# Graph attention on 6144 nodes: each node's own edge taken out of the gathered list, and the adjacency loaded as bf16

### Which function is being tuned?

```python
def _L0_gnn_ref(x, adj, W, a1, a2):        # x [6144, 512], adj [6144, 6144] int32, W [8, 512, 64]
    h = jnp.einsum('ni,hif->hnf', x, W)
    s1 = jnp.einsum('hnf,hf->hn', h, a1)
    s2 = jnp.einsum('hnf,hf->hn', h, a2)
    scores = jax.nn.leaky_relu(s1[:, :, None] + s2[:, None, :], negative_slope=0.2)
    scores = jnp.where(adj[None] > 0, scores, -9e15)
    att = jax.nn.softmax(scores, axis=-1)
    out = jnp.einsum('hnm,hmf->hnf', att, h)
    out = jnp.transpose(out, (1, 0, 2)).reshape(N, 8 * 64)
    return jax.nn.elu(out)

h = jnp.maximum(_layernorm(x, axis=-1), 0.0)
x = x + _L0_gnn_ref(h, adj, W, a1, a2)
```

### What does the change do?

Each node's own edge is dropped from the decoded list; its row is loaded from the table by itself: nine gathered chunks and one straight load (`OWN`), whose probabilities are computed once for all tiles. The adjacency loads move to GpSimd's queue and convert int32 to bf16; a row lies over four partitions, so that TensorE packs in four tiles of 32 columns; VectorE makes zeros and ones. The row stores move to the sync engine's queue. The check counts crowded words in place of the sum of the adjacency's entries.

```diff
-CHUNKS = 10
+CHUNKS = 9
+OWN = CHUNKS
+QUARTERS = 4
+BAND = P // QUARTERS
+        raw = [adj_sb[:, b, 0:N // 2].bitcast(BF16) for b in range(3)]
+        def quarter_rows(ap, t):
+            return rows(ap, t).rearrange("(g i) (q c) -> (i q) g c", g=QUARTERS, q=QUARTERS)
 # sync engine, first stage
-                if has(3):
-                    sp.wait_ge(mask_done, t - 2)
-                sp.dma_start(adj_sb[:, r % 3, :], rows(adj, t)).then_inc(adj_landed[r % 3], 16)
+                if has(1):
+                    b = (r - 1) % 3
+                    sp.wait_ge(h_copied, t)
+                    sp.dma_start(rows(table, t - 1), row_sb[:, b, :]).then_inc(row_stored[b], 16)
 # sync engine, second stage
+                    if has(2):
+                        sp.wait_ge(aggregated, t - 1)
+                    sp.dma_start(gath[(r + 1) % 3][:, OWN, 0:HF],
+                                 table[bass.ts(t + 1, P), 0:HF]).then_inc(own_landed[(r + 1) % 3], 16)
 # GpSimd, first stage (the row stores leave it)
+                    if has(3):
+                        pool.wait_ge(mask_done, t - 2)
+                    pool.dma_start(raw[r % 3].rearrange("p (g c) -> p g c", g=QUARTERS),
+                                   quarter_rows(adj, t)).then_inc(adj_landed[r % 3], 16)
 # ScalarE
-                    nc.scalar.activation(mask[:, r % 2, :], adj_sb[:, r % 3, :], ACT.Relu,
-                                         accum_out=adj_sum[:, bass.ds(t, 1)]).then_inc(mask_done, 1)
+                    nc.scalar.copy(s2_own[:, bass.ds(t - 1, 1), :], h_ps[b][:, 1:2, HALF:HALF + H])
 ...
+                    nc.scalar.copy(gath[b][:, OWN:OWN + 1, HF:ROW], own_prob[:, bass.ds(t - 1, 1), :])
 ...
-                    for c in range(MULT_DVE + 1, CHUNKS):
+                    for c in range(MULT_DVE + 1, OWN):
                         weigh((r - 1) % 3, c)
+                    act.wait_ge(own_landed[(r - 1) % 3], landed(i, r, 1, 3))
+                    weigh((r - 1) % 3, OWN)
 # VectorE, first in each node_step
+            def to_mask(t, i, r, used):
+                dve.wait_ge(adj_landed[r % 3], landed(i, r, 0, 3))
+                if used:
+                    dve.wait_ge(words_packed, t - 1)
+                nc.vector.tensor_scalar(mask[:, r % 2, :], raw[r % 3], 0.0, None, ALU.is_gt).then_inc(mask_done, 1)
 # VectorE, in decode
+                nc.vector.tensor_copy(last_key[:, bass.ds(t0, PAIR)], keys[:, :, SLOTS - 1]).then_inc(step, 1)
+                nc.vector.tensor_tensor(rest3[:].rearrange("p u s -> p (u s)"), rest[:, 2, :], high[:, 2, :],
+                                        ALU.subtract).then_inc(step, 1)
+                nc.vector.tensor_reduce(crowded[:, bass.ds(t0, PAIR)], rest3[:], AX_X, ALU.max).then_inc(step, 1)
 ...
+                for u in range(PAIR):
+                    nc.vector.tensor_scalar(others[:, u], cand[:, :, u, :], own_id[:, bass.ds(t0 + u, 1)], None,
+                                            ALU.not_equal).then_inc(step, 1)
+                nc.vector.tensor_tensor(cand0[:], cand[:].rearrange("p l u s -> p u l s"), others[:],
+                                        ALU.mult).then_inc(step, 1)
+                nc.vector.tensor_reduce(absent[:, bass.ds(t0, PAIR)], others[:].rearrange("p u l s -> p u (l s)"),
+                                        AX_X, ALU.min).then_inc(step, 1)
 # TensorE, packing
-                    nc.tensor.matmul(words_ps[b][:], ones2[:], column[:], start=True, stop=False)
-                    for j in range(SLICES):
-                        last = nc.tensor.matmul(words_ps[b][:], weigh[:, j, :], mask[:, b, j * WORDS:(j + 1) * WORDS],
-                                                start=False, stop=(j == SLICES - 1))
+                    for g in range(QUARTERS):
+                        band = slice(g * BAND, (g + 1) * BAND)
+                        nc.tensor.matmul(words_ps[b][band, :], ones_b[:], column[:], start=True, stop=False)
+                    for k in range(STEPS):
+                        for g in range(QUARTERS):
+                            band = slice(g * BAND, (g + 1) * BAND)
+                            at = g * QUARTER + k * WORDS
+                            last = nc.tensor.matmul(words_ps[b][band, :], weigh[:, k, :], mask[:, b, at:at + WORDS],
+                                                    start=False, stop=(k == STEPS - 1))
```

More of the change, by code:

```diff
@@ L35, in gat_preln_kernel @@
     SLICES = N // WORDS
+    QUARTER = N // QUARTERS
+    STEPS = QUARTER // WORDS
     EDGES = CHUNKS * P
@@ L42, in gat_preln_kernel @@
     HALF = HF // 2
-    assert N % (2 * P) == 0 and D % P == 0 and BANKS <= 4 and HF == 512 and SLICES * WORDS == N and GROUP * EXPW <= 512
+    assert N % (2 * P) == 0 and D % P == 0 and BANKS <= 4 and HF == 512 and QUARTERS * STEPS * WORDS == N and GROUP * EXPW <= 512
     table = nc.dram_tensor("node_table", [N, ROW], F32, kind="Internal").ap()
@@ L66, in gat_preln_kernel @@
         ident_b = sb("ident_b", [P, P], BF16)
-        weigh = sb("weigh", [P, SLICES, P], BF16)
+        quarter_of = sb("quarter_of", [P, QUARTERS, BAND], F32)
+        weigh = sb("weigh", [P, STEPS, BAND], BF16)
         before = sb("before", [P, P], BF16)
         ones_f = sb("ones_f", [P, P], F32)
-        ones2 = sb("ones2", [2, P], BF16)
+        ones_b = sb("ones_b", [P, BAND], BF16)
         low_bits = sb("low_bits", [2, WORDS], F32)
         high_bit = sb("high_bit", [2, WORDS], F32)
-        column = sb("column", [2, WORDS], BF16)
+        column = sb("column", [P, WORDS], BF16)
         edge_no = sb("edge_no", [P, EDGES], F16)
@@ L83, in gat_preln_kernel @@
         mask = sb("mask", [P, 2, N], BF16)
-        gath = [adj_sb[:, b, 0:CHUNKS * ROW].bitcast(F32).rearrange("p (c w) -> p c w", c=CHUNKS) for b in range(3)]
+        gath = [adj_sb[:, b, 0:(CHUNKS + 1) * ROW].bitcast(F32).rearrange("p (c w) -> p c w", c=CHUNKS + 1) for b in range(3)]
+        raw = [adj_sb[:, b, 0:N // 2].bitcast(BF16) for b in range(3)]
         mask_flat = mask[:].rearrange("p b n -> p (b n)")
@@ L137, in gat_preln_kernel @@
         values = sb("values", [P, T, XW], F32)
-        adj_sum = sb("adj_sum", [P, T], F32)
+        own_id = sb("own_id", [P, T], F32)
+        absent = sb("absent", [P, T], F32)
+        present = sb("present", [P, T], F32)
+        others = sb("others", [P, PAIR, LAYERS, SLOTS], F32)
+        cand0 = sb("cand0", [P, PAIR, LAYERS, SLOTS], F32)
+        s2_own = sb("s2_own", [P, T, H], F32)
+        own_z = sb("own_z", [P, T, H], F32)
+        own_zl = sb("own_zl", [P, T, H], F32)
+        own_top = sb("own_top", [P, T, H], F32)
+        own_topl = sb("own_topl", [P, T, H], F32)
+        own_exp = sb("own_exp", [P, T, H], F32)
+        own_prob = sb("own_prob", [P, T, H], F32)
+        crowded = sb("crowded", [P, T], F32)
+        last_key = sb("last_key", [P, T], F32)
+        rest3 = sb("rest3", [P, PAIR, SLOTS], F32)
         degree = sb("degree", [P, T], F32)
@@ L194, in gat_preln_kernel @@
         gathered = [sem(f"gathered{b}") for b in range(3)]
+        own_landed = [sem(f"own_landed{b}") for b in range(3)]
+        own_score_done, own_exp_done, own_prob_done = sem("own_score_done"), sem("own_exp_done"), sem("own_prob_done")
         score_done, prob_done, weighted, act_weighted, aggregated = (
@@ L208, in gat_preln_kernel @@
         dense_att, dense_elu, dense_out_done = sem("dense_att"), sem("dense_elu"), sem("dense_out_done")
+        WEIGHED = QUARTERS - 1 + STEPS
         UNROLL = 6
@@ L279, in _ @@
             sp.dma_start(a_sb[:, 1, :], a2.rearrange("h f -> (h f)").partition_broadcast(P)).then_inc(a2_landed, 16)
-            each_tile(sp, load, 0)
+            each_tile(sp, load, 1)
             sp.wait_ge(hn_done, T)
+            sp.wait_ge(gath_zeroed, 3)
+            for b in range(3):
+                sp.wait_ge(row_stored[b], 16 * (T // 3))
+            sp.dma_start(gath[0][:, OWN, 0:HF], table[bass.ts(0, P), 0:HF]).then_inc(own_landed[0], 16)
             def residual(i, r, has):
                 t = UNROLL * i + r
+                if has(-1):
+                    if has(2):
+                        sp.wait_ge(aggregated, t - 1)
+                    sp.dma_start(gath[(r + 1) % 3][:, OWN, 0:HF],
+                                 table[bass.ts(t + 1, P), 0:HF]).then_inc(own_landed[(r + 1) % 3], 16)
                 if has(0):
@@ L322, in _ @@
             nc.gpsimd.memset(ones_f[:], 1.0).then_inc(pool_const, 1)
-            nc.gpsimd.memset(ones2[:], 1.0).then_inc(pool_const, 1)
+            nc.gpsimd.memset(ones_b[:], 1.0).then_inc(pool_const, 1)
             nc.gpsimd.memset(eps[:], EPS).then_inc(pool_const, 1)
+            nc.gpsimd.memset(column[:], 0.0).then_inc(pool_const, 1)
             nc.gpsimd.memset(minus1[:], -1.0).then_inc(pool_const, 1)
@@ L335, in _ @@
                            allow_small_or_imprecise_dtypes=True).then_inc(pool_const, 1)
-            pool.wait_ge(pool_const, 9)
```

(132 more changed lines are left out.)

### What does the profiler show before the change?

One profiled execution on the slowest core, in us unless ns is written; L12 is line 12 of the kernel. 1 busy time (PEld: TensorE's weight loads), 2 busy tenths in 40 slices (PEclk: granted clock), 3 DMA queues, 4 the chain that ended last, 5 costly groups with the idle time before them and its releaser, 6 DMA issues.

```text
span 1197.4 us, 18815 instructions
## 1 busy us (share of the span) xinstructions
PE 909.3 (76%) x5407; PEld 699.0 (58%) x5431; DVE 803.2 (67%) x2200; ACT 837.3 (70%) x1826; POOL 611.6 (51%) x546
## 2 busy tenths in 40 slices
PE   0898878787878873867888788678878788778775
PEld 0565655555555552656666576566757576556664
DVE  5588788778787886456666566566656566566654
ACT  0998888888888864656667666566656676666663
POOL 1000000000000056777877878777787777777780
PEclk9999999999999995998898898988988998998888
DMA  8999999999999934677777776776666777777762
GB/s 289 406 423 430 426 431 428 426 433 423 434 425 429 428 146 118 162 198 201 194 198 198 198 201 194 202 199 188 196 193 191 200 201 196 200 200 200 196 189 79
DMA packets 74437, 319.38 MB, mean 267 GB/s; under 512 B 18651, under 2 KB 18651, under 8 KB 68256
## 3 DMA queue, kind: packets, MB, share of 16 engines
q1 hardware_dynamic: 32160, 190.33, 39.1%
q0 software_dynamic: 42240, 128.61, 38.6%
HBM read 305.53 MB, written 25.36 MB: 276 GB/s over the span
## 4 chain that ended last, share of the span: by engine, by line
POOL 33%; issue 31%; DMA 21%; DVE 5%; ACT 5%; PE 3%; POOLq 1%; SPq 1%; ACTq 0%; DVEq 0%
POOL adj_sb L365 33%; DMA adj_sb<-in_adj 19%; ACT mask L417 2%; PE psum L931 1%; ACT hn L406 1%; PE psum L909 1%; DMA adj_sb<-node_table,index 1%; POOLq L365 1%; ACT row_sb L432 1%; DMA a_sb<-in_L_gnn_a 1%; PE psum L974 1%; ACT hn_t L422 0%; PE psum L976 0%; DVE hn L516 0%; DVE w_sb L520 0%
## 5 line engine op out<-in xcount | busy, mean ns | idle before, releaser
L365 POOL DMA_INDIRECT adj_sb<-node_table,index x480 | 568.3, 1184 | 155.6 <-issue 141.9
L974 PE MATMUL psum<-adj_sb,mask 128*128 128x256 f32 x960 | 330.9, 430 | 164.2 <-DVE adj_sb L714 164.2
L974 PEld LDWEIGHTS psum<-adj_sb,mask 128*128 128x128 f32 x960 | 197.2, 214 | 217.3 <-DVE adj_sb L714 143.4
L976 PE MATMUL psum<-adj_sb,mask 128*128 128x264 f32 x960 | 323.4, 422 | 0.0
L417 ACT ACTIVATE mask<-adj_sb 128x6144 bf16<-128x6144 int32 x48 | 255.6, 5326 | 50.6 <-DMA adj_sb<-in_adj 50.6
L448 ACT ACTIVATE adj_sb<-adj_sb 128x64 f32<-128x64 f32 x1152 | 285.3, 338 | 1.6
L347 POOL DMA_DIRECT2D node_table<-row_sb x48 | 26.1, 545 | 402.7 <-ACT row_sb L432 402.7
L976 PEld LDWEIGHTS psum<-adj_sb,mask 128*128 128x128 f32 x960 | 203.8, 212 | 34.5
L714 DVE TENSOR_TENSOR adj_sb<-adj_sb 128x1024 f32<-128x1024 f32 x144 | 193.6, 1399 | 17.8 <-ACT adj_sb L458 17.8
L458 ACT ACTIVATE adj_sb<-score 128x80 f32<-128x80 f32 x48 | 12.9, 269 | 237.3 <-DVE score L735 235.1
L909 PE MATMUL psum<-w_sb,hn_t 128*128 128x264 f32 x768 | 178.7, 386 | 0.1
(11 more groups left out here) (124 smaller groups left out, 1149.2 us busy)
## 6 DMA issues: line engine op xcount, KB each, us to landing
adj_sb<-in_adj SPq DMA_DIRECT2D x48, 3072.0 KB, 17.7
x_sb<-in_x SPq DMA_DIRECT2D x96, 256.0 KB, 10.3
node_table<-row_sb POOLq DMA_DIRECT2D x48, 260.0 KB, 9.1
out<-out_sb SPq DMA_DIRECT2D x48, 256.0 KB, 4.3
adj_sb<-node_table,index POOLq DMA_INDIRECT x480
w_sb<-in_L_gnn_W SPq DMA_DIRECT2D x8, 128.0 KB, 3.6
a_sb<-in_L_gnn_a SPq DMA_DIRECT2D x2, 256.0 KB, 6.2
```

The costliest lines, as they stand in the source:

```text
L365: nc.gpsimd.indirect_dma_start(gath[r % 3][:, c, :], None, table, bass.IndirectOffsetOnAxis(index[:, r % 2, c:c + 1], 0), bounds_check=N - ...
L974: nc.tensor.matmul(to[:, 0, 0:HALF], one_hot, gath[b][:, c, 0:HALF], start=(c == 0), stop=(c == CHUNKS - 1))
L976: last = nc.tensor.matmul(to[:, 1, 0:HALF + H], one_hot, gath[b][:, c, HALF:ROW], start=(c == 0), stop=(c == CHUNKS - 1))
```

### How fast was the old version?

| what | value |
|---|---|
| time, median of three | 1198.48 us |
| the profiled execution | 1199.06 us, its span 1197.4 us |
| PE, DVE, ACT, POOL busy | 909.3, 803.2, 837.3, 611.6 us |
| DMA busy, slices 2 to 14 of 40 | 0.9 or more, about 425 GB/s |
| DMA busy, slices 18 to 38 of 40 | 0.6 to 0.7, about 197 GB/s |
| chain that ended last | GpSimd's gathers 33%, issue 31%, DMA 21% (19% of it the adjacency) |

### Faster or slower?

Change in run time: +22.4%.

The changed kernel takes 1465.18 us against 1197.88 beside it: 1.224 times as long, with a 95% interval of 1.2198 to 1.2281. The forecast was 1215 us, with a range up to 1280.

What follows compares the result with a forecast made beforehand. VectorE was taken to bound the first stage at 10.5 us a tile (+79 us), and GpSimd's gathers the second (-62 us). The sum was 1198 + 79 - 62 = 1215 us, range 1160 to 1280.

Steps and rivals of the forecast that it cites:

- the sum: Whole kernel: 1198 us before, plus 79 us in the first stage, minus 62 us in the second, gives 1215 us.
- VectorE then needs 10.5 us a tile and becomes the limit: First stage: VectorE's 7.96 us chain plus 1.9 for the new pass and 0.65 for the decode; +79 us.
- the 1.29 us that VectorE waited for x in two tiles: First stage: left out of VectorE's chain, taking two tiles' 17.21 us as about 7.96 us a tile.
- That the kernel would be slower: Whole kernel: 1215 us forecast against 1198 us; slower given a chance of 0.66.
- the reason given: First stage: VectorE's added work makes it the limit at 10.5 us a tile, +79 us, exceeding the second stage's 62 us gain.
- The second stage gives back: Second stage, bound by GpSimd's gathers: a tenth fewer gathers saves 1.3 us x 48 = 62 us.
- some more for the decode: First stage, VectorE: some seven short operations a pair, by estimate 1.3 us, 0.65 us a tile.
- VectorE's pass: First stage: VectorE's new pass over 6144 bf16 elements takes 1.9 us, scaled from 0.546 us for 1280 two-byte elements.
- The converting transfer: First stage, adjacency loads: if slower than 10.5 us a tile, the kernel would be worse than forecast; no separate chance given.

### Why was the prediction wrong?

**The main cause was in no term of the sum.** The change moved the row stores into the sync engine's queue, ahead of each load of x. A store waits until ScalarE has copied the products of the tile before, and a load of x behind it can't be issued earlier, although its buffer is free: the sync engine waited 714.8 us in all at the stores and 1.4 us at the loads of x. With the load put ahead of the store, and all else of the change kept, the kernel took 1226.88 us instead of 1465.18: 238 us are the place of one transfer in a queue. With only the wait for ScalarE's copies put back on that load it took 1425.17 us in one run, so the wait makes most of it. And in the old kernel, with the loads of x in GpSimd's queue, going from ahead of the row store to behind it cost 364 us (1276.42 to 1640.65, one run each).

**The step that failed:** "VectorE then needs 10.5 us a tile and becomes the limit". The forecast had VectorE's work alone set the pace of the first stage. It took the 1.29 us that VectorE waited for x in two tiles as slack that a slower stage would swallow, and put that wait at nothing, without asking where the load of x would stand after the change. In the changed kernel the wait was 8.66 us in the two tiles looked at and 249 us in all, against 21.6 before, and a tile took 15.2 us. As slack it was rightly read for a load that is issued early: with x ahead of the store, and VectorE as loaded as in the changed kernel, 9.6 us of the wait were left in all. Behind the store, the issue of x hangs on VectorE itself: on its pass over the adjacency, TensorE's packing behind it, the products of the tile before in TensorE's order, ScalarE's copies, the store, and then x, for which VectorE waits again; 29.75 us for two tiles. The diff shows the two lines under each other; what had to be asked was what each entry of that queue waits for, and who needs the next one.

That the kernel would be slower was forecast and came out. For the 28 us that are left with x ahead of the store, the reason given holds; for the other 238 of the 267 us it was luck, since their cause was not in the forecast.

**The terms that were counted were about right,** as the kernel with x ahead of the store shows, whose 1226.88 us lie inside the forecast's range. The first stage takes 10.4 us a tile (forecast 10.5), and the first gather starts 87 us later than before (543.7 against 456.4 us; forecast 79). The second stage gives back 60 us (681.3 instead of 741.0 us; forecast 62), for nine gathers a tile instead of ten. Together that is 27.6 us by the spans. It is also why the change would have lost a little even with a good queue order: VectorE carries 1.76 us more a tile for the pass and some more for the decode, while the 5.3 us pass that ScalarE lost had itself waited for the adjacency, 50.6 us in all. That VectorE sets this pace of 10.4 us is read from the trace: it waits 2.7 us in all in front of its pass and 9.6 us for x, and from 320 to 520 us the chain that ended last holds nothing but VectorE's instructions and the issue time between them. It wasn't tried by a run of its own, and the DMA share of 0.98 between 100 and 400 us leaves the transfers little room to go faster.

**VectorE's pass** was put at 1.9 us by scaling a 0.546 us row of 1280 elements, and measured 1.758 us, 6144 / 1758 = 3.5 elements a ns. The Trainium skill, "VectorE: DVE Perf Modes", section "The perf-mode tier table (the rule you actually need)", gives this operation its fastest tier for bf16 in SBUF: 693 ns for 2048 elements, by estimate 3.0 elements a ns, against 1227 ns, by estimate 1.7 a ns, for fp32. The trace, with 3.5, agrees with the fastest one.

**The converting transfer** was named as a danger and is not the cause: it kept 10.4 us a tile once x came in time. That it stands in GpSimd's queue is not a choice. The Trainium skill, "DMA: Bandwidth & Descriptors", section "SWDGE vs HWDGE vs iDMA", lets only GpSimd issue a transfer that changes the type. All 48 loads of the adjacency were issued by GpSimd here; the row stores had left its queue for the sync engine's.

### What carries over to other kernels?

When a change moves a transfer to another engine's queue, write down for each transfer there what it waits for and what stands behind it: a load that is ready early loses its lead behind a store that becomes ready late. Put loads that are needed ahead in front of stores of finished work. And before a short wait in the profile is counted as slack, ask what its transfer will stand behind after the change, and whether that hangs on the engine that waits: here the same wait was 9.6 us with the load in front of the store, and 249 us behind it.

### What did the runs show of the hardware?

- The converting transfer wrote half the bytes and took no less time. In the run with x ahead, GpSimd's queue (q0) took 83.3% of the 16 DMA engines' time over 300 us for 45.30 MB of bf16, which are 28.8 tiles: 8.7 us of all engines for a tile. In the kernel before, the queue with the adjacency and x (q1) took 93.3% of 300 us for 35 tiles of both, 8.0 us a tile. The row split over four partitions and the queue changed with the conversion, and no run tells them apart. The two lines (packets, MB, share), after with x ahead and before:

```profile
q0 software_dynamic: 15209, 45.30, 83.3%
```

```profile
q1 hardware_dynamic: 10082, 119.14, 93.3%
```

- TensorE's granted clock was lower where it worked less: 0.99 while it was busy 324 of 390 us in the old first stage, 0.79 while it was busy 179 of 300 with x ahead of the store, 0.70 while it was busy 280 of 700 in the changed kernel. The first is its upper level nearly throughout, the others are means over its two levels (1.2 and 2.4 GHz). The sixteen products of a tile, which lie in the round that set the pace, took 4.49 us in one such round. By mean, a product took 386 ns before and 438 in the changed kernel. It took 438 with x ahead too, so slower products are not among the 238 us between these two.
